# Three shared down tiles ahead of the experts' last product become five behind it, with rows loaded first

### What is the reference?

```python
def _L1_ffn_ref(x, gate_w, w1, w2, w3, sw1, sw2, sw3):
    DIM = 512; INTER = 352; N_EXPERTS = 16; TOP_K = 2; N_SHARED = 2
    SHARED_INTER = N_SHARED * INTER                      # 704
    def _swiglu(t, wa, wb, wo):
        h = jax.nn.silu(t @ wa.T) * (t @ wb.T)
        return h @ wo.T
    t = x.reshape(-1, DIM)
    scores = jax.nn.softmax(t @ gate_w.T, axis=-1)
    weights, indices = jax.lax.top_k(scores, TOP_K)
    y = jnp.zeros_like(t)
    for e in range(N_EXPERTS):
        w_e = jnp.sum(jnp.where(indices == e, weights, 0.0), axis=-1)
        y = y + _swiglu(t, w1[e], w3[e], w2[e]) * w_e[:, None]
    z = _swiglu(t, sw1, sw3, sw2)                        # the shared expert
    return y + z

# the residual step around it
x = x + tanh(g_ffn[1]) * _L1_ffn_ref(layernorm(x), ...)
```

### What does the change do?

`BEFORE` becomes 2: two shared down tiles stand in front of and among the first expert's steps, and five stand at the end, one matmul group of the first of these ahead of the last down product and the rest behind it. The two in front are woven with the first two `rows_first` and `up_first`. The PSUM banks of the shared tiles are dealt anew, so that only one of the five waits for a bank. The sync engine issues the rows of experts 0 and 1 ahead of the second loads of weights (expert 2), and both loads of expert 3 wait for two shared tiles; ScalarE converts the rows of expert 0 before it splits the weights of expert 1. At the end VectorE adds both blocks of the read-back rows into the token tiles 4 to 6 before their shared sums, so that for these three the shared sum is the last addition and releases the store.

```diff
--- before.py
+++ after.py
@@ -51,7 +51,7 @@
 ROWS_MAX = 29
 EXTRA_MIN = 3
 ROW = D + 2
-BEFORE = 4
+BEFORE = 2
 LN_EPS = 1e-5
 Z_EPS = 1e-6
 P_EPS = 1e-8
@@ -233,7 +233,7 @@
         land_h = [land_s] * 4 + [landing(f"land_h{m}", A_HL[m], TOK) for m in (4, 5)]
         hsh = [halves(31744 + m * TOK, A_HL[m], land_h[m], TOK) for m in range(6)]
         sh2_kept = at_r(896, 6, D)
-        h4_kept = at_r(3968, TOK - BEFORE * P)
+        h4_kept = at_r(A_Q, TOK - BEFORE * P)
         silu1 = [at(45824 + i * TOK, 2, HALF) for i in range(2)]
 
         A_E = A_KV - 16
@@ -445,7 +445,7 @@
             return k1_last if b == B - 1 else k1
 
         KEY_BANK = (6, 5, 4, 6)
-        SHARED_BANK = (4, 5, 0, 1, 0, 1, 2)
+        SHARED_BANK = (7, 1, 2, 0, 1, 4, 5)
 
         def summed(n):
 
@@ -536,27 +536,25 @@
             load_up(1)
             load_down(0)
             load_down(1)
-            sp.wait_ge(ff_mm, MC + 6)
+            sp.wait_ge(ff_h, MC + 6)
+            sp.wait_ge(scattered, 16 * 2 * NT)
             sp.wait_ge(up_ld[0], 16)
-            load_up(2)
+            load_rows(0)
+            sp.wait_ge(up_ld[1], 16)
+            load_rows(1)
             sp.wait_ge(dn_ld[0], 32)
             load_down(2)
-            sp.wait_ge(ff_h, MC + 6)
-            sp.wait_ge(scattered, 16 * 2 * NT)
-            sp.wait_ge(up_ld[1], 16)
             sp.wait_ge(up_ld[0], 32)
-            load_rows(0)
-            load_rows(1)
+            load_up(2)
+            sp.wait_ge(up_ld[1], 32)
+            load_rows(3)
             sp.wait_ge(up_ld[0], 48)
             load_rows(2)
-            sp.wait_ge(up_ld[1], 32)
-            load_rows(3)
             sp.wait_ge(h_high, MC + 8)
-            sp.wait_ge(y_mm, 3 * NT + BEFORE - 1)
+            sp.wait_ge(h_high, MC + 9)
+            sp.wait_ge(y_mm, 3 * NT + BEFORE)
             sp.wait_ge(up_ld[1], 48)
             load_up(3)
-            sp.wait_ge(h_high, MC + 9)
-            sp.wait_ge(y_mm, 3 * NT + BEFORE)
             sp.wait_ge(dn_ld[1], 32)
             load_down(3)
             for e in range(NSLOT, NE):
@@ -625,7 +623,10 @@
                     first = P + j * TOK + t * P
                     sp.dma_start(back[t][j], y_dram[first:first + P, :]).then_inc(back_ld[t][j], 16)
             for t in range(0, NT, 2):
-                sp.wait_ge(out_st, 1 + t)
+                if t < BEFORE + 2:
+                    sp.wait_ge(out_st, 1 + t)
+                else:
+                    sp.wait_ge(y_sv, 3 * NT + t + 1)
                 sp.dma_start(out_t[t], x[:, t, :]).then_inc(x_ld, 16)
             sp.wait_ge(x_ld, 16 * (NT + 1))
 
@@ -1034,8 +1035,12 @@
             pe.wait_ge(w_low, nth("sh2"))
 
             def shared_part(t, first, end):
-                if first == 0 and 2 <= t < NT - 1:
-                    pe.wait_ge(y_sv, 3 * NT + t - 1)
+                if first == 0 and t == 1:
+                    pe.wait_ge(ff_silu, MC + 6)
+                if first == 0 and t == 2:
+                    pe.wait_ge(ff_h, MC + 6)
+                if first == 0 and t == 4:
+                    pe.wait_ge(y_sv, 3 * NT + 2)
                 into = ps[:, SHARED_BANK[t], :]
                 for m in range(first, end):
                     z = SH_CHUNKS[m]
@@ -1043,9 +1048,9 @@
                         pe.wait_ge(h_low, MC + m + 1)
                     h, w = ([half[0:z, t * P:(t + 1) * P] for half in hsh[m][:2]],
                             [half[0:z, m, :] for half in sh2[:2]])
-                    if t >= BEFORE - 1:
+                    if t >= BEFORE:
                         w[0] = sh2_kept[0:z, m, :]
-                        if t >= BEFORE and m == 4:
+                        if m == 4:
                             h[1] = h4_kept[0:z, (t - BEFORE) * P:(t - BEFORE + 1) * P]
                     mm(into, h[0], w[0], start=m == 0, stop=False)
                     mm(into, h[0], w[1], start=False, stop=False)
@@ -1053,14 +1058,15 @@
                 if end == 6:
                     last.then_inc(y_mm, 1)
 
-            for t in range(BEFORE - 1):
-                shared_part(t, 0, 6)
+            shared_part(0, 0, 5)
+            shared_part(1, 0, 1)
+            shared_part(0, 5, 6)
 
             pe.wait_ge(tables_set, 1)
             last3, last2, last1, tiles = counts(pe)
 
             def rows_first(e):
-                pe.wait_ge(up_ld[e % 2], (48, 32, 64, 48)[e] if e < NSLOT else 32 * (e // 2 + 1))
+                pe.wait_ge(up_ld[e % 2], (32, 32, 64, 48)[e] if e < NSLOT else 32 * (e // 2 + 1))
                 for k in range(KC):
                     last = nc.tensor.transpose(ps[:, 6, k * P:(k + 1) * P], xr[e % NSLOT][:, k * P:(k + 1) * P], ident[:])
                 last.then_inc(xg_tr, 1)
@@ -1111,11 +1117,10 @@
                 last.then_inc(hx_tr, 1)
 
             rows_first(0)
-            pe.wait_ge(h_high, MC + 8)
-            shared_part(BEFORE - 1, 0, 3)
+            shared_part(1, 1, 5)
             up_first(0)
             rows_first(1)
-            shared_part(BEFORE - 1, 3, 6)
+            shared_part(1, 5, 6)
             hidden_T(0)
             for n in range(1, NE):
                 up_first(n)
@@ -1431,7 +1436,7 @@
 
             def expert_high(e):
 
-                act.wait_ge(up_ld[e % 2], (16, 16, 32, 64)[e] if e < NSLOT else 32 * (e // 2 + 1))
+                act.wait_ge(up_ld[e % 2], (16, 16, 48, 64)[e] if e < NSLOT else 32 * (e // 2 + 1))
                 if e >= 2:
                     act.wait_ge(gu_mm, e - 1)
                 elif e == 1:
@@ -1464,12 +1469,12 @@
                 act.wait_ge(xg_tr, n + 1)
                 fn(xgT_r[0], ps[:, 6, :].rearrange("p (k t) -> p k t", k=KC), ACT.Copy).then_inc(xg_sv, 1)
 
+            rows_high(0)
             expert_high(1)
             fn(sh2_kept[:, 0:4], sh2[0][:, 0:4].bitcast(F32), ACT.Copy).then_inc(h_high, 1)
             fn(sh2_kept[0:96, 4:6], sh2[0][0:96, 4:6].bitcast(F32), ACT.Copy).then_inc(h_high, 1)
             act.wait_ge(h_low, MC + 5)
             fn(h4_kept[0:96], hsh[4][1][0:96, BEFORE * P:TOK].bitcast(F32), ACT.Copy).then_inc(h_high, 1)
-            rows_high(0)
             for n in range(NE - 1):
                 silu_tile(n)
                 rows_high(n + 1)
@@ -1490,7 +1495,10 @@
                 first = P + TOK + t * P
                 act.dma_start(back[t][1], y_dram[first:first + P, :]).then_inc(back_ld[t][1], 16)
             for t in range(1, NT, 2):
-                act.wait_ge(out_st, 1 + t)
+                if t < BEFORE + 2:
+                    act.wait_ge(out_st, 1 + t)
+                else:
+                    act.wait_ge(y_sv, 3 * NT + t + 1)
                 act.dma_start(out_t[t], x[:, t, :]).then_inc(x_ld, 16)
 
 
@@ -1964,13 +1972,14 @@
             shared_low(3)
             shared_hidden(4)
             shared_low(4)
+            last3, last2, last1, tiles = counts(dve)
             shared_hidden(5)
             shared_low(5)
 
-            def shared_out(t):
+            def shared_out(t, added=None):
                 dve.wait_ge(y_mm, 3 * NT + t + 1)
-                if t >= BEFORE:
-                    dve.wait_ge(back_add, t + 1)
+                if added is not None:
+                    dve.wait_ge(back_add, added)
                 v.scalar_tensor_tensor(x[:, t, :], ps[:, SHARED_BANK[t], :], tg[:, 3:4], x[:, t, :], ALU.mult, ALU.add
                                        ).then_inc(y_sv, 1)
 
@@ -1980,14 +1989,7 @@
                     dve.wait_ge(w_high, nth("sh2") + 2 * e + i + 1)
                     v.tensor_tensor(part[1], part[2], part[0].bitcast(F32), ALU.subtract).then_inc(w_low, 1)
 
-            shared_out(0)
             expert_low(0)
-            shared_out(1)
-            expert_low(1)
-            dve.wait_ge(tables_set, 1)
-            last3, last2, last1, tiles = counts(dve)
-            for t in range(2, BEFORE - 1):
-                shared_out(t)
 
             def tile_hidden(n):
                 dve.wait_ge(gu_mm, n + 1)
@@ -2033,6 +2035,8 @@
 
             rows_low(0)
             ends_first(0)
+            shared_out(0)
+            expert_low(1)
             for n in range(NE):
                 tile_hidden(n)
                 if n + 1 < NE:
@@ -2064,17 +2068,18 @@
             for t in range(NT):
                 dve.wait_ge(back_ld[t][0], 16)
                 v.tensor_tensor(x[:, t, :], x[:, t, :], back[t][0], ALU.add).then_inc(back_add, 1)
-            for t in range(BEFORE, NT - 1):
-                shared_out(t)
+            for t in range(BEFORE, BEFORE + 2):
+                shared_out(t, t + 1)
             for t in range(NT):
-                if t == NT - 1:
-                    shared_out(t)
                 dve.wait_ge(back_ld[t][1], 16)
-                if t < BEFORE:
+                if t < BEFORE or t >= BEFORE + 2:
                     dve.wait_ge(back_add, t + 1)
                 else:
                     dve.wait_ge(y_sv, 3 * NT + t + 1)
```

(5 more changed lines are left out.)

### What does the profiler show before the change?

The page is one execution under the profiler, slowest core; times in us unless marked ns, Lnnn a source line. Parts: engine busy times, 40 slices in busy tenths (PEclk is TensorE's granted clock), DMA queues, the critical chain, the costliest instruction groups (busy, mean ns, idle before and its releaser), DMA issues.

```text
span 935.2 us, 17871 instructions
## 1 busy us (share of the span) xinstructions
PE 905.6 (97%) x7728; PEld 745.9 (80%) x7728; DVE 528.6 (57%) x827; ACT 349.1 (37%) x510; POOL 77.4 (8%) x90
## 2 busy tenths in 40 slices
PE   5999999999999999999999999999999999999995
PEld 5878787878787878788999888887788788877654
DVE  6665455454545555785444344698666567667225
ACT  4632333333333333565342311344542544443210
POOL 0000000000000000410000000013003312123110
PEclk9999999999999999999999999999999999999998
DMA  9001010101020102129900100700402679999837
GB/s 347 10 28 35 1 35 1 35 1 35 1 80 2 35 1 70 45 55 297 310 4 1 33 13 1 275 3 1 165 22 80 217 257 365 358 359 308 289 137 259
DMA packets 30767, 106.98 MB, mean 114 GB/s; under 512 B 3522, under 2 KB 4546, under 8 KB 26978
## 3 DMA queue, kind: packets, MB, share of 16 engines
q1 hardware_dynamic: 25154, 87.46, 27.0%
q0 software_dynamic: 4672, 16.82, 5.5%
q10 hardware_dynamic: 864, 1.57, 0.4%
HBM read 87.18 MB, written 18.66 MB: 113 GB/s over the span
## 4 chain that ended last, share of the span: by engine, by line
PE 83%; DVE 9%; ACT 3%; DMA 2%; issue 2%; POOL 0%; SPq 0%; DVEq 0%; ACTq 0%; POOLq 0%
PE ps L644 20%; PE ps L645 19%; PE ps L646 18%; PE ps L1103 5%; PE ps L724 4%; PE ps L707 4%; PE ps L1089 3%; PE ps L912 2%; PE ps L914 2%; PE ps L913 2%; DVE arena_r L1981 1%; DVE arena L1834 1%; PE ps L746 1%; PE ps L693 1%; DMA arena<-token_rows 1%
## 5 line engine op out<-in xcount | busy, mean ns | idle before, releaser
L644 PE MATMUL ps<-arena_r 128*125 128x512 f32 (+2 forms) x544 | 206.4, 379 | 3.7 <-DVE arena_r L1515 3.0
L645 PE MATMUL ps<-arena_r 128*125 128x512 f32 (+2 forms) x544 | 198.5, 365 | 0.0
L646 PE MATMUL ps<-arena_r 128*125 128x512 f32 (+2 forms) x544 | 198.1, 364 | 0.0
L644 PE MATMUL ps<-hT,arena_r 128*128 128x448 f32 (+1 forms) x368 | 136.5, 371 | 2.6 <-DVE hT L1560 1.3
L646 PE MATMUL ps<-hT,arena_r 128*128 128x448 f32 (+1 forms) x368 | 134.4, 365 | 0.0
L645 PE MATMUL ps<-hT,arena_r 128*128 128x448 f32 (+1 forms) x368 | 134.4, 365 | 0.0
L644 PEld LDWEIGHTS ps<-arena_r 128*125 128x125 f32 (+1 forms) x544 | 102.0, 188 | 22.5 <-issue 5.8
L646 PEld LDWEIGHTS ps<-arena_r 128*125 128x125 f32 (+1 forms) x544 | 102.0, 187 | 13.8
L645 PEld LDWEIGHTS ps<-arena_r 128*125 128x125 f32 (+1 forms) x544 | 102.2, 188 | 10.8
L1177 ACT ACTIVATE arena<-arena,mbias,mscale 125x448 f32<-125x448 f32 x96 | 66.1, 752 | 101.9 <-DVE arena L1642 101.9
L644 PEld LDWEIGHTS ps<-hT,arena_r 128*128 128x128 f32 (+1 forms) x368 | 68.3, 186 | 11.6 <-issue 2.3
(11 more groups left out here) (248 smaller groups left out, 1296.4 us busy)
## 6 DMA issues: line engine op xcount, KB each, us to landing
land_e<-in_e SPq DMA_DIRECT2D x16, 1408.0 KB, 9.1
arena<-in_e SPq DMA_DIRECT2D x21, 512.0 KB, 8.4
sorted_rows<-arena POOLq DMA_DIRECT2D x1, 7453.0 KB, 56.9
arena<-in_e SPq DMA_DIRECT2D x5, 1408.0 KB, 6.4
land_c<-in_ctx SPq DMA_DIRECT2D x8, 752.0 KB, 4.2
arena<-sorted_rows SPq DMA_DIRECT2D x21, 257.0 KB, 11.3
land_w<-in_gu SPq DMA_DIRECT2D x8, 512.0 KB, 16.2
arena<-in_e SPq DMA_DIRECT2D x21, 192.0 KB, 12.1
```

The lines of the kernel that those rows point to most:

```text
L644: mm(into, a[0], w[0], start=begins and i == 0, stop=False)
L645: mm(into, a[0], w[1], start=False, stop=False)
L646: last = mm(into, a[1], w[0], start=False, stop=ends and i == len(operands) - 1)
```

### How long did it take before?

| | before |
|---|---|
| time, median of 3 runs | 936.74 us (936.47 to 938.22) |
| profiled execution | 936.98 us, span 935.2 us |
| PE busy | 905.6 us (97%) |
| DVE busy | 528.6 us (57%) |
| ACT busy | 349.1 us (37%) |
| POOL busy | 77.4 us (8%) |
| mean granted TensorE clock | 0.996 |
| HBM read, written | 87.18 MB, 18.66 MB |

### What was predicted before the run?

Bounds: TensorE's order in front, then full DMA engines and scatter landings, the read-back at the end. TensorE's end, 925.4 + 8.4 - 4.2 = 929.6 us, plus sum and store gave a 933.1 us span; time 934.6 us, range 931.8 to 937.0.

### Did it help?

New time over old: 0.9954, so close to no change.

| | before | after |
|---|---|---|
| time, median | 936.61 us (12 runs, 933.88 to 942.40) | 932.75 us (12 runs, 930.11 to 935.61) |
| ratio to before, 95% interval | 1 | 0.9954 (0.9934 to 0.9974) |
| profiled execution | 936.98 us, span 935.2 us | 935.41 us, span 933.6 us |
| start of the shared down tiles in it | 734.55 us | 737.53 us |
| end of the span from that start | 200.65 us | 196.07 us |

What follows compares the result with a forecast made beforehand.

Steps and rivals of the forecast that it cites:

- the front is bound by TensorE's own work: Start of the expert stage: TensorE's own order of work is the bound; from 757.4 us the DMA engines are full too.
- the end by the read-back: End, kernel before: the last shared tile leaves TensorE at 925.4 us, but its sum runs only at 930.85 us.
- the experts start some 8.4 us earlier: Front: two fewer shared down tiles, 4.3 us each, ahead of the experts start them some 8.4 us earlier.
- the experts come early, find the DMA engines behind and wait: Expert stage: TensorE waits for the stream of loads, so 4.2 us is counted for the stage.
- the prediction's own reckoning: Load stream: starts 8.4 us earlier, then carries expert 3's load for 4.1 us, so it gains 4.3 us.
- the forecast's 4.2 us: Expert stage: the gain counted for its end, out of a start 8.4 us earlier.
- TensorE's tail then sets the end: End: TensorE is done at 929.6 us, one sum (0.74 us) and the store (2.8 us) follow; span ends about 933.1 us.
- The size: Whole kernel: the span ends 2.1 us earlier, a time of 934.6 us.
- the forecast's sum: TensorE's end: 925.4 + 8.4 - 4.2 = 929.6 us, then one sum and the store.
- the experts may keep the whole 8.4 us: Expert stage, alternative case: the full earlier start lasts to the end, time 930.4 us.
- The strongest way to a slower result: Expert loop: scatters' landing sets the pace from the first tiles, experts end only 1 us earlier, time 937.9 us.

### Why the time fell, and where the prediction was right and wrong

The main cause: two shared down tiles, 8.4 us of TensorE work, were moved from in front of the experts to the end, where TensorE had stood idle for 9.8 us while the last results were scattered and read back. There most of their time is hidden. From the last expert tile's silu to the end of the span the kernel before took 28.5 us and the kernel after 30.2 and 30.4 us in two profiles, so of 8.3 us added at the end only 1.7 to 1.9 stick out. (Five profiles of kernels with three tiles at the end show 27.5 to 29.1 us, which makes it 1.1 to 2.8.) With 7.0 us of this work left out of the kernel after, that stretch fell by only 3.1 to 3.3 us. In front, the change brought the first expert's silu (ScalarE's step behind its gate and up products) 4.05 us earlier and the second's 4.7 us.

These two terms give 4.7 less 1.7 to 1.9, that is 2.8 to 3.0 us, which lies inside the interval of the measured gain (2.4 to 6.2 us around 4.3). The other 1.3 to 1.5 us may be less waiting in the expert loop. The time from the second silu to the last was 3.9 us above the shortest seen in the kernel before, and 2.4 and 0.0 us above it in two profiles of the kernel after. But this term differs as much between two executions of one kernel, and no run pins it down.

The load order is a condition, not the cause. With rows loaded first and expert 3's loads late, but no tile moved, the kernel took 937.4 us where before took 935.8 and after 931.8 us on the same chip. With the tiles moved and the old load order it took 934.4 us against 934.8 before: TensorE then waits 3.56 us for the rows. Nor is it enough to have less work in front: with 30 matmuls (7.0 us) left out of the front of the kernel before, the first silu came only 0.24 us earlier. With the rows first alone, without the later load of expert 3, the ratio to before was 0.9963 (0.9941 to 0.9986) with no earlier start in its trace. That ratio remains unexplained; the whole load order measured 1.0010 (0.9980 to 1.0040), and the two intervals just touch.

Point by point:

- That the front is bound by TensorE's own work, and the end by the read-back while TensorE has long finished: right for the kernel before. In the kernel after the last sum waits 2.26 us for TensorE instead.
- That the experts start some 8.4 us earlier: wrong, the first silu came 4.05 us earlier and the second 4.7. The forecast took the moved work at full price (its 8.4 is twice 4.2 us, the tile from start to start, where it quotes 4.3). First, only 30 of the 36 matmuls, 7.0 us, stood ahead of the first silu. Second, TensorE's four register loads of the tile counts now stand just behind a tile that had waited for its input, with few queued matmuls to cover them: 1.85 us idle. Behind that gap the granted clock was 0.51 for 3.4 us, worth some 1.5 us. With the register loads moved ahead of the tiles, the first silu came another 3.56 us earlier, 7.6 in all (7.0 of moved work, and the rest out of the 0.81 us that TensorE idled in its first tile before), the second 8.3 us, and the time was 929.33 us. The prediction did not ask what the sequencer would do in a front that had become short.
- That the experts come early, find the DMA engines behind and wait, so that only 4.2 us of their lead are left when they end: this step failed. The full stream of loads started 5.4 us earlier, not 8.4, as the second tile ends only behind the first expert's gate and up products (17.4 us from the start of the stage, against 22.8 before). Less the 4.1 us that it now spends on the load of expert 3, it gains 1.3 us by the prediction's own reckoning, and TensorE's lead of 4.7 us should have shrunk to that. It did not: at the last silu the lead was 6.3 us in one profile and 8.6 in the other. With the register loads moved as well, the lead at the second silu was 8.3 us and at the last 11.5 us. The DMA engines are full in both kernels (share 1.03 over 85 us of the loop), but no step of the loop grew up to expert 14 in the kernel after. I had priced the lead of TensorE as if each microsecond of it ahead of the stream of loads were lost. What the loop did wait for, in the kernel before, was the landing of its scatters (17.4 us in seven waits of VectorE). With the up load of expert 3 issued later and nothing else changed, the loop stayed at 7.2 us a step up to expert 14, and the waits came back among the last tiles (one step of 10.42 us), at no gain in time. That the forecast's 4.2 us resemble what the front gave to the first silu, 4.05 us, is chance.
- That TensorE's tail then sets the end, with a sum and a store behind it: right. Predicted were 3.5 us from TensorE's last matmul to the end, measured 3.2.
- The size: predicted 2.1 us of gain, measured 4.3. The term that was too small is the lead at the end of the experts, 4.2 us where the profiles show 6.3 and 8.6. With 6.3 in its place the forecast's sum gives 4.2 us. The range of 931.8 to 937.0 us held the result of 932.75 all the same, since a start that was overestimated and a loss in the loop that did not come partly cancel.
- That the experts may keep the whole 8.4 us, which the forecast held possible at a time of 930.4 us, is what the kernel with the register loads moved does: 8.3 us at the second silu and 929.33 us.
- The order of the sums at the end was given no term of its own, and it is small: undone, the distance from TensorE's end to the end of the span grew from 3.2 to 4.2 us, and the kernel took 933.3 us, ratio 0.9981 (0.9963 to 0.9998).
- The strongest way to a slower result, scatters that set the pace from the first tiles, did not happen in any of the six profiles with two tiles in front: their steps stayed at 7.2 us through expert 14.

What stays open: why the loop's excess over its shortest time was 2.1 to 3.9 us in the five kernels with four tiles in front and 0.0 to 2.4 us in the six profiles with two (the ranges overlap); why two kernels with four tiles in front and no earlier start, the one with the rows first and the one with 30 matmuls left out, still measured 0.4% less than before; and what ScalarE's new order in the front, rows of expert 0 before the weights of expert 1, is worth alone.

### What carries over to other kernels?

Work that nothing waits for belongs under the longest idle stretch of its engine, and the price of moving it is what sticks out of that stretch: here 1.7 to 1.9 us for 8.3 us of matmuls. Before you count the other end at full price, list what the emptied place had hidden: here the load of the first rows (3.56 us of waiting if it stays late) and four register loads of the sequencer (1.85 us, and 1.5 us more by the lower clock). A lead that goes into a loop near the DMA limit is not lost by that alone, as here with 4.7 and with 8.3 us of it: find out what the loop waits for in the trace, and compare stages from a common start when the executions of one kernel differ by more than the gain.

### What did the runs show of the hardware?

- TensorE's four register loads cost nothing or 1.85 us by their place. In the kernel before, two full tiles of matmuls that waited for nothing stood ahead of them, and the transposes behind them began with no idle time. In the kernel after only three matmuls stood between them and a wait, and they left 1.85 us idle. Moved ahead of the tiles, they left none. The Trainium skill, page "TensorE: Matmul & The Clock Gate", in the table at its head, gives the engine a queue of 64 instructions. The traces agree with a queue that covers the loads as long as it holds work; its size no run here shows.
- One idle stretch of about 1.9 us was followed by a lower granted clock in three of the four profiles with this front: 0.51 over 3.4 us in the kernel after, 0.57 over 3.4 us in its second profile, 0.56 over 3.4 us in the kernel with the old order of sums (0.50 within it; the levels are 1.2 and 2.4 GHz, so a value between them mixes the two). In the fourth, the kernel after with less work in the last two tiles, it was followed by none: clock 1.00, and the first silu at 14.67 in place of 16.2 us. So the lower clock costs 1.5 us here, and whether it comes varies. The Trainium skill, page "TensorE: Matmul & The Clock Gate", section "Part 1: The HAM clock gate (the "warmup" mystery)", gives the gate these two levels and says that the number of slow matmuls differs between runs of one kernel; the profiles agree, with six, seven and seven shared matmuls behind the gap that started 0.42 us or more apart in the first three, and none in the fourth. The windows of the fourth:

```profile
742.60:744.60 2.00, 0.14 (x1) 0.00 (x0) 2.00 (x2) 0.54 (x1) 0.00 (x0) 1.00 1.15 415
744.60:748.00 3.40, 3.39 (x17) 2.87 (x18) 2.53 (x6) 2.70 (x3) 0.19 (x1) 1.00 0.97 393
```

- Weight loads that took longer to land did not make the scatters slower. In the kernel before the up loads of 1.4 MB landed 8.2 to 9.9 us after their issue and the first scatters 7.2 to 8.8 us after theirs; in the kernel after, 10.0 to 13.0 and 6.6 to 8.2 us (medians of stretches of 15 us).
